# Sixteen indirect scatters on GpSimd, as one job or as sixteen jobs, in a decoder layer

## The edit

The job "dispatch" of a block, which issued all sixteen scatters, becomes sixteen jobs with one scatter each, `dispatch_d` apart: 0.3 of a head in blocks 0 and 1, 0.02 in block 2. The first stands where the one job stood, and it alone waits for the slots. Other numbers of the list move too, and with the hold times (`HOLD`) the choice of PSUM banks.

```diff
-ATT = dict(project=-2.2, turn_keys=1.648, q_features=0.8, values_0=0.051, values_1=0.185, state=2.7,
+ATT = dict(project=-2.194, turn_keys=1.648, q_features=0.8, values_0=-0.391, values_1=0.185, state=2.7,
...
-CHAIN = dict(first=3.86, first_d=0.011, out=4.03, out_d=0.204, norm1=4.79, turn=5.51, queries=5.52, scores=6.84,
+CHAIN = dict(first=3.86, first_d=0.011, out=4.03, out_d=0.204, norm1=4.79, turn=5.51, queries=5.52, scores=6.373,
              scores_d=0.068, maxima=9.38, probs=9.86, probs_d=0.164, norm2=14.298, cross=15.35, gate=15.7,
-             route0=16.61, up=16.426, route1=16.75, route2=19.495, down=18.22, route3=21.62, prefix=22.36,
-             dispatch=23.98, keep=25.463, ends=27.507)
+             route0=16.61, up=17.419, route1=16.75, route2=19.495, down=18.22, route3=21.62, prefix=22.36,
+             dispatch=23.98, keep=25.463, ends=27.507, dispatch_d=0.3)
...
-CHAIN_2 = dict(first=3.327, first_d=0.031, out=4.1, out_d=0.176, norm1=4.64, turn=5.55, queries=5.692, scores=6.84,
-               scores_d=0.067, maxima=9.404, probs=9.71, probs_d=0.134, norm2=14.207, cross=14.922, gate=16.498,
-               route0=16.508, up=16.86, route1=17.347, route2=18.787, down=17.417, route3=18.977, prefix=19.717,
-               dispatch=19.785, keep=19.795, ends=19.805)
+CHAIN_2 = dict(first=3.234, first_d=0.031, out=4.1, out_d=0.179, norm1=4.648, turn=5.542, queries=5.684, scores=6.832,
+               scores_d=0.067, maxima=9.396, probs=9.702, probs_d=0.134, norm2=14.199, cross=14.914, gate=16.336,
+               route0=16.346, up=16.457, route1=17.339, route2=18.765, down=18.569, route3=19.299, prefix=19.709,
+               dispatch=19.777, keep=19.787, ends=19.797, dispatch_d=0.02)
...
-        put(start + at["dispatch"], "dispatch", b, 0)
+        for n in range(NT * TOPK):
+            put(start + at["dispatch"] + n * at["dispatch_d"], "dispatch", b, n)
...
                 elif kind == "dispatch":
-                    pool.wait_ge(*slots_ready(b, 1))
-                    for j in range(NT * TOPK):
-                        pool.indirect_dma_start(
-                            rows_in[GROUP_OF[b]], bass.IndirectOffsetOnAxis(ap=slot_i[:, b, j:j + 1], axis=0),
-                            row_mem[:, b % 2, j // TOPK, :], None).then_inc(scattered[b].sem, 16)
+                    if n == 0:
+                        pool.wait_ge(*slots_ready(b, 1))
+                    pool.indirect_dma_start(
+                        rows_in[GROUP_OF[b]], bass.IndirectOffsetOnAxis(ap=slot_i[:, b, n:n + 1], axis=0),
+                        row_mem[:, b % 2, n // TOPK, :], None).then_inc(scattered[b].sem, 16)
```

More of the change, by code:

```diff
@@ L104 @@
             k_features=0.49, output=0.486, project_out=0.237, turn_stream=0.182, queries=0.86, scores=0.5,
-            turn_maxima=0.309, probs=0.564, weigh=0.5, turn_cross=0.5, gate=0.02, shared_up=0.23, shared_down=0.66,
-            prefix=1.23, pack=0.49, weights=1.294, tile_turn=0.97, tile_up=0.5, tile_down=0.5, dense_gate=0.49,
+            turn_maxima=0.309, probs=0.564, weigh=0.5, turn_cross=0.5, gate=0.494, shared_up=0.23, shared_down=0.817,
+            prefix=1.23, pack=0.49, weights=1.416, tile_turn=0.97, tile_up=0.5, tile_down=0.5, dense_gate=0.49,
@@ L107 @@
             dense_up=0.578, dense_weigh=0.86)
-MISC = dict(keys=3.313, tail=8.0, setup=-0.906, setup_d=1.0, load_x=2.087, split_x=-5.05, load_stream=12.607,
-            experts_0=-7.44, experts_1=1.045, rows_in=-2.436, up=2.0, down=4.0)
+MISC = dict(keys=3.313, tail=8.0, setup=-0.906, setup_d=1.0, load_x=2.087, split_x=-4.922, load_stream=12.607,
+            experts_0=-7.44, experts_1=1.147, rows_in=-2.436, up=2.0, down=4.0)
 def schedule():
@@ L211 @@
 END = dict(first=-4.3, first_d=0.2, out=-4.09, out_d=0.483, norm1=-0.225, turn=-0.215, queries=-0.05, scores=-0.04,
-           scores_d=0.211, maxima=8.09, probs=9.4, probs_d=0.252, norm2=17.98, cross=19.68, gate=20.63, route0=20.907,
-           up=21.4, route1=21.245, route2=21.811, down=22.657, route3=21.97, weights=23.422, dense=23.719,
-           dense_d=2.121, dense_2=1.322, pick=0.895, keep=1.749, sum=5.091, sums=37.0, sums_d=1.0, sums_n=0.437)
+           scores_d=0.211, maxima=7.973, probs=9.4, probs_d=0.252, norm2=17.98, cross=19.68, gate=20.63,
+           route0=20.907, up=21.4, route1=21.015, route2=21.811, down=22.657, route3=21.97, weights=23.654,
+           dense=23.719, dense_d=2.121, dense_2=1.322, pick=0.895, keep=1.749, sum=5.091, sums=37.0, sums_d=1.0,
+           sums_n=0.437)
 def end_jobs(put_at, at):
```

## What the kernel has to compute

```python
q, k, v = heads(Wq), heads(Wk), heads(Wv)              # 16 heads of 64
qp, kp = favor_plus(q, W_feat), favor_plus(k, W_feat)  # exp(x @ W - |x|^2 / 2), 128 features
y = causal_linear_attention(qp, kp, v)                 # a scan over the tokens
x = layernorm(x + y @ Wo)
att = softmax(q2 @ k2.T * scale)                       # 32 half heads, 77 context tokens
x = layernorm(x + (att[:, :, 0] - lam * att[:, :, 1]) @ v2)
topk_idx, topk_weight = gate(x)                        # 4 of 16 experts
y = sum over the 4 of topk_weight * (silu(x @ g[e]) * (x @ u[e])) @ d[e]
x = layernorm(x + y + shared_expert(x))
```

## The kernel as it stood

| | us |
|---|---|
| time, median of 3 runs | 895.66 (894.06 to 896.76) |
| time of the profiled execution | 894.74 |
| its span | 892.8 |
| TensorE (PE) busy | 764.5 (86%) |
| VectorE (DVE) busy | 572.7 (64%) |
| ScalarE (ACT) busy | 475.8 (53%) |
| GpSimd (POOL) busy | 370.7 (42%) |
| the 48 scatters (L935) | 46.4 busy, 36.8 idle before them |
| the 48 low parts of probabilities (L920) | 56.5 busy |
| the 64 low parts of squares (L907) | 78.1 busy |
| share of L935 in the chain that ended last | 3% |

### Profiler output for the unedited kernel

How to read it: one execution, slowest core, us unless ns; L and a number is a source line. 1 busy time by engine, 2 the same in 40 slices (tenths; PEclk the granted TensorE clock), 3 DMA queues, 4 the chain that set the end, 5 groups by cost and what they waited for, 6 DMA issues and landing times.

```text
span 892.8 us, 24105 instructions
## 1 busy us (share of the span) xinstructions
PE 764.5 (86%) x9348; PEld 517.1 (58%) x9348; DVE 572.7 (64%) x1516; ACT 475.8 (53%) x968; POOL 370.7 (42%) x428
## 2 busy tenths in 40 slices
PE   2889998998899999879989988997569898799962
PEld 1456665754666675546657656665436685577531
DVE  7576634357757757757675776467748657853667
ACT  3777766355785535557753546651014765464231
POOL 4233322111695211489722128320513554266663
PEclk9999999999999999979999999999769999999997
DMA  8264466022000002120200033051553333232552
GB/s 287 84 178 154 128 139 177 1 64 84 2 25 3 1 1 61 41 91 2 61 1 2 5 105 116 17 218 59 186 167 103 115 115 113 84 106 73 188 174 85
DMA packets 57701, 80.77 MB, mean 90 GB/s; under 512 B 15096, under 2 KB 45944, under 8 KB 57080
## 3 DMA queue, kind: packets, MB, share of 16 engines
q1 hardware_dynamic: 50936, 62.71, 23.2%
q0 software_dynamic: 5376, 15.47, 4.7%
q10 hardware_dynamic: 1280, 1.05, 0.5%
HBM read 42.65 MB, written 33.41 MB: 85 GB/s over the span
## 4 chain that ended last, share of the span: by engine, by line
PE 51%; DVE 19%; POOL 11%; ACT 8%; issue 5%; SPq 4%; DMA 2%; ACTq 1%; DVEq 0%
PE ps L1574 26%; PE ps L1580 9%; PE ps L1670 4%; POOL rows_in L935 3%; PE ps L1657 3%; POOL prob L920 3%; SPq L717 3%; PE ps L1638 2%; ACT qk L1006 1%; PE ps L1779 1%; DVE xmax L1433 1%; PE ps L1848 1%; DVE rows L1269 1%; ACT square L1009 1%; DMA late_mem<-ffn_w 1%
## 5 line engine op out<-in xcount | busy, mean ns | idle before, releaser
L907 POOL TENSOR_TENSOR qk<-square,qk 128x512 f16<-128x512 f32 x64 | 78.1, 1221 | 177.1 <-ACT qk L1012 177.1
L912 POOL TENSOR_SCALAR_AFFINE_SELECT attn_mem<-attn_mem 128x512 f32<-128x512 f32 x64 | 42.6, 666 | 163.9 <-ACT attn_mem L1027 163.8
L1580 PE MATMUL ps<-attn_mem 128*64 128x65 f32 x1920 | 106.6, 226 | 4.5 <-POOL attn_mem L912 2.3
L1580 PEld LDWEIGHTS ps<-attn_mem 128*64 128x64 f32 x1920 | 96.8, 138 | 5.8 <-issue 5.0
L942 POOL DMA_INDIRECT rows_out<-attn_mem,dest x64 | 63.0, 984 | 84.4 <-ACT attn_mem L1130 73.1
L1574 PE MATMUL ps<-x_split,w_qkv 128*128 128x512 f16 x384 | 95.6, 387 | 0.0
L1384 DVE SCALAR_TENSOR_TENSOR qk<-ps,qk 128x512 f16<-128x512 f32 x64 | 44.1, 690 | 67.7 <-ACT square L1009 67.6
L1006 ACT ACTIVATE qk<-ps 128x512 f16<-128x512 f32 x64 | 38.5, 601 | 57.9 <-PE ps L1574 57.8
L1574 PE MATMUL ps<-w_qkv,x_split 128*128 128x512 f16 x192 | 47.0, 388 | 18.2 <-DVE w_qkv L1177 16.4
L935 POOL DMA_INDIRECT rows_in<-rows,slot_i x48 | 46.4, 967 | 36.8 <-DVE slot_i L1342 22.8
L1574 PEld LDWEIGHTS ps<-x_split,w_qkv 128*128 128x128 f16 x384 | 33.4, 99 | 47.8 <-issue 14.4
(11 more groups left out here) (303 smaller groups left out, 2040.7 us busy)
## 6 DMA issues: line engine op xcount, KB each, us to landing
attn_mem<-rows_in SPq DMA_DIRECT2D x64, 144.0 KB, 2.6
late_mem<-ffn_w SPq DMA_DIRECT2D x17, 384.0 KB, 4.5
rows_in<-zero_row SPq DMA_DIRECT2D x32, 144.0 KB, 3.7
up_split<-late_mem SPq DMA_DIRECT2D x16, 256.0 KB, 2.7
x_stage<-xT SPq DMA_DIRECT2D x4, 512.0 KB, 5.8
down_split<-late_mem SPq DMA_DIRECT2D x16, 128.0 KB, 3.3
rows<-x SPq DMA_DIRECT2D x4, 512.0 KB, 4.2
xq<-late_mem SPq DMA_DIRECT2D x32, 64.0 KB, 2.1
```

Of the source, the lines that this page charges most:

```text
L907: pool.tensor_tensor(parts[:, 3, :], square[:, n % 2, :], parts[:, 2, :], ALU.subtract).then_inc(p_sql.sem, 1)
L912: pool.affine_select(out=att[:, (H * b + n) % 3, :, :], in_=att[:, (H * b + n) % 3, :, :], compare_op=ALU.is_ge, fill=0.0, base=0, pattern ...
L1580: ins = pe.matmul(dst[at:at + COLS, :], lhs[:, at:at + COLS], rhs, start=start, stop=stop)
```

## Expected

TensorE was taken to bound most of the kernel, and POOL where the change acts in block 0. Terms for blocks 0, 1 and 2 summed as 895.7 + 2 - 3 - 2 = 892.7 us, range 885 to 900.

## On the chip

The kernel now needs 0.87% more time.

The kernel after the change took 903.36 us (median of 10 executions, 900.88 to 906.38), the kernel before 895.84 us (10 executions, 892.35 to 897.16). The ratio is 1.0087, with a 95% interval of 1.0068 to 1.0106: slower by 0.9%. The profiled execution of the kernel after took 910.07 us, longer than all the timed ones, so its 15.3 us over the profile before are twice the difference of the medians; I use it for where the time goes, and the medians for how much.

A forecast was written before the change was run, and what follows sets the result against it.

The forecast's parts named there:

- the moved jobs only in block 2: Block 2: shifts of the gate, the shared expert and the routing bring its scatters forward, estimated at 2 us gained.
- The end of the probabilities is set by POOL's sum, which is the same, plus idle time: +2 us.: Block 0's scatters and block 1's low probabilities: POOL's unchanged sum plus idle time left early by the spread costs 2 us.
- the count of nine scatters: Of block 0's sixteen, seven fall ahead of block 1's low probabilities and nine among them, putting 11.5 us into that stretch.
- Block 0 gets back about 6 us ahead of the probabilities, and the clock with them.: End of block 0's scatter burst: some 3 us lost to the low clock and a little more beside it return.
- the lull: End of block 0's scatter burst, where PE does 2.65 us of work in 5 at a granted clock of 0.61.
- Block 1 gives 3 us.: Block 1's burst: only block 2's chain follows, without low probabilities for POOL; PE is busy 4.86 of 5; gain 3 us.
- Block 2 gives 2 us.: Block 2's scatters stay one burst; shifts of gate, shared expert and routing bring them forward, gaining 2 us.
- The way to the other side: Nine scatters delay weighing block 1's probabilities 11.5 us, 6 return, blocks 1 and 2 give nothing: 901 us; slower 0.26.

## Looking back

### Why the prediction was wrong

I forecast 892.7 us, faster; the kernel took 903.36 us, slower by 0.87% (0.68 to 1.06), outside the range of 885 to 900 us.

**The main cause: both halves of the change lose, each by a term that the sum left out.** With the scatters back as one burst, the other numbers of the change alone cost 0.65% (0.34 to 0.96). The split alone, with every other number as before, cost 12.8 us (907.78 against 895.01). Both together cost 0.87%; what the split adds to the other numbers, 4.4 us by the medians and some 2 us by the ratios, is not clear of noise.

**First, the split: VectorE is held up beside POOL.** The nine of block 0's scatters that now stand among block 1's low probabilities make POOL run late, and VectorE's operations with two operands in SBUF wait beside its rows of operations. A multiplication of 16 elements per partition took 4.68 us and ended 0.05 us behind the fifth POOL operation in a row; eight of them took 13.1 us where they had taken 5.5; PE was busy 0.73 us of 5 beside the longest. In the split alone, leaving that small multiplication out gave 898.44 us, while leaving it out of the kernel before changed nothing measurable (894.88): 9.3 of the 12.8 us are this wait. It was not left out of the kernel after, where the same waits are in the trace (2.67, 2.78 and 4.68 us) but their price was not measured. With all sixteen scatters ahead of the first low probability the time was 896.29 us, and with only block 1's scatters spread 895.74 us: no cost. The Trainium skill says in "SBUF — State Buffer", under "SBUF: two separate sides", that GpSimd and a VectorE operation with two SBUF inputs share a port pair (against a GpSimd operation that reads SBUF) which one of them holds for a whole instruction while the other is blocked. The traces agree that VectorE is blocked until a POOL operation ends; they go beyond it in that it was passed over at up to four ends in a row.

**Second, the other numbers: values ahead of what they read.** The diff also moves half of the next block's value projections 0.44 of a head forward and the split of x, which they read, 0.13 of a head back. PE waited 3.61 us for that split in block 0, and six matmuls behind the wait took 2.72 us in place of 1.47, at a granted clock of 0.66. These two numbers alone, put into the kernel before, took 905.91 us (+11.1). Put back in the kernel after, they returned 3.2 us. I had priced the moved jobs only in block 2.

**How they add up.** The costs don't add: alone they are 12.8 us (split) and 11.1 (values), together with all remaining numbers 7.5, so 12.8 + 11.1 - 7.5 = 16.4 us are taken back by overlap and by the remaining numbers. Seen of it are 3.1 us at block 3's split of x, which took 4.49 us in the split alone and 1.35 us in the kernel after, and about 3 us in block 2's routing. In the profiles with the other numbers PE took 3.6 us more over block 0's burst and the probabilities with the split than without (62.2 and 65.8 us), in place of 8.2. Where the rest is won is open, and no run has the other numbers without the two of the values.

**"The end of the probabilities is set by POOL's sum, which is the same, plus idle time: +2 us."** This is the step that failed. The place was right, the count of nine scatters too, and even the sum, as far as it goes: from the projection ahead of block 0's burst to the end of the probabilities PE took 58.2 us before, 60.5 us with the split but without the multiplication (+2.3), and 66.5 us with the split and the multiplication (+8.2). The 5.9 us between them are the term that was put at nothing. I took POOL's busy share for the whole cost of POOL's work: I asked what waits for POOL's results, and not which other engine is held up while POOL works. The profile before had a sign of it: its eight multiplications took 0.68 us each on average in that stretch, and the shortest of all, 0.17 us.

**"Block 0 gets back about 6 us ahead of the probabilities, and the clock with them."** Right. From the projection of x ahead of the lull to the one behind it PE took 14.4 us before and 7.8 us with the split alone, and the six matmuls of the second took 1.47 us in place of 2.68. The granted clock in the three windows from 390 to 405 us was 1.00, 0.93 and 0.73 with the split alone and 1.00 throughout without the multiplication, where the kernel before had 0.61, 0.50 and 0.87. With steps of 0.11 of a head, which leave one mask behind the last scatter, nothing was won (14.5 us).

**"Block 1 gives 3 us."** It gave nothing measurable: 895.74 us, ratio 0.9988 (0.9962 to 1.0013). PE was busy 4.86 us of 5 in the window that I had read, which speaks against a gain and not for one; and from 530 to 560 us of the kernel before, PE's waits were for ScalarE (1.6 us) and VectorE (1.4 and 1.2), none for POOL.

**"Block 2 gives 2 us."** Right in its sign, as far as single profiles tell. The first scatter of block 2 was 15.0 us late where head 13 of block 3 was 17.9 us late, 2.9 us won, and 4.4 us with the scatters as one burst; without the new numbers of block 2 nothing was won (11.0 to 11.2).

**The way to the other side** was named as 901 us, from the nine scatters holding back the weighing for their 11.5 us, of which only 6 come back. The 6 us came back, and the total came near partly by luck: through the probabilities PE lost 8.9 us without the multiplication and 14.8 us with it, not 11.5, and the moved values, which it does not name, made up the rest.

### What to carry to other kernels

Before work is moved between the jobs of GpSimd, look at which VectorE operations in that stretch have two operands in SBUF (or copy from SBUF to SBUF) and stand on the path. If a tiny one takes several times its shortest duration, it is held up by GpSimd, and more work there can cost more than its own time. Here a burst in a quiet stretch was cheaper than the same work spread into a full one. Read all numbers of a reordering, not those that its title names: for each job that moves ahead, ask whether what it waits for has moved ahead too. Letting waiting jobs through a burst paid 6.5 us where the bounding engine had waited for them, and nothing where it waited for other engines.

### What the runs showed of the hardware

- A VectorE multiplication of 16 elements per partition with both operands in SBUF took 0.17 us at its shortest and up to 4.68 us beside a row of POOL operations. In the traces of the kernel before, the kernel after and the seven runs that keep it, all those of over 0.25 us ended within 0.05 us of the end of a POOL operation.
- There were 152 of them. 137 ended at the first end of a POOL operation behind their start, whether or not the next one followed at once: so did all that waited in the kernel before from 400 to 440 us (1.01 us or less), where POOL was busy 4.92 us of 5. The other 15 ended at the third to fifth end, and behind that end POOL always made a pause, of 0.16 to 0.58 us; in ten of them it was 0.57 or 0.58 us, in which POOL waited for VectorE's own next result. The kernel before has one of these, 2.49 us at 555.41 us, behind block 1's burst. What decides whether VectorE gets its turn between two POOL operations is not settled by these runs.
- Most scatter jobs cost POOL 0.96 to 0.99 us plus a gap of 0.30 us behind another scatter, and of 0.15 to 0.17 us behind a tensor operation. Sixteen jobs instead of one cost nothing measurable by themselves (0.9988 and 1.0013 of the time before, both intervals holding 1).
- Behind one wait of PE of 3.61 us six matmuls took 2.72 us in place of 1.47; the granted clock of that 5 us window was 0.66 on average. In the kernel before, where the wait is missing, it was 1.00.
